# The int16 subtraction of key positions: four blocks of one head in place of one block of four heads

## The chip, the cores and the metric

One core of one Trainium2 chip runs the whole program. The metric is the time of one execution on the device in microseconds (us); the time of a kernel is the median of its runs. The profile is one further execution, recorded by the hardware profiler. Engine names as the profile has them: PE (TensorE, matrix multiplications; PEld its weight loads), DVE (VectorE), ACT (ScalarE), POOL (GpSimd), SP (SyncE).

## The reference, cut to what matters

128 sequences of 128 tokens pass through five layers: a token embedding with fusion, a state-space mixer, a product-key memory, an attention and a mixture of experts. The change lies in the memory. For each token and each of 8 heads, two sets of 64 keys are scored, the best 16 of either side are taken, and of the 256 sums of pairs the best 16 are kept and weighted by a softmax:

```python
sim = jnp.einsum('pbnhd,pkhd->pbnhk', q, pk_keys)
scores, idx = jax.lax.top_k(sim, PK_TOPK)
...
score = (scores[0][..., :, None] + scores[1][..., None, :]).reshape(b, n, HEADS, PK_TOPK * PK_TOPK)
final_scores, pk_idx = jax.lax.top_k(score, FINAL_TOPK)
...
k = jnp.einsum('bnhk,bnhkd->bnhd', kv_scores, keys_table[ind])
v = jnp.einsum('bnhk,bnhkd->bnhd', kv_scores, values_table[ind])
```

## The kernel before, in words

The tokens of one sequence stand on the 128 partitions. Four heads of the memory fetch their 16 rows per token from memory: POOL issues 64 indirect transfers per sequence (L554), ACT scales each row by its weight (L801), DVE adds them up (L1456, L1462, L1463). The other four heads (DENSE = 4) fetch nothing: their table lies in SBUF, and PE multiplies it with a weight for every one of 4096 pairs of keys. That is the dense loop of 32 units: matmuls L1057, L1061 and L1065, an exponential and a clipped difference on ACT (L781, L767), and eight f32 matmuls per unit (L1095).

For this loop DVE must say, for every key of every dense head and both sides, whether it is among the 16 best and up to which partner it counts. This is the last part of `select`, and the change lies in it. `marks` (128 x 2 x 4 x 16, int16; L1403 and L1405) holds for each side, head and rank 32 times the chosen key's number plus a count. `key_steps` (128 x 64 x 16, int16) holds 32 times the key's number, once per rank. Per side, L1410 subtracts the second from the first for all 4 heads, 64 keys and 16 ranks into `gaps` (4096 int16 elements per partition); L1413, L1416, L1418 and L1420 take the unsigned minimum over the 16 ranks by halving, and L1425 keeps it where it is under 32 and writes it as bf16 to `pieces`, which PE transposes with L1047 for the dense loop of the next round. `done()` (L1111) is a drain of DVE: it stands after the subtraction, ahead of L1413. None stands between the L1416 of the first side and the subtraction of the second.

The order of all work is written out by hand. One round advances five parts, each at another sequence: mixer three sequences ahead, select two, dense and sums one, after none. Every part is a generator that yields between its steps; `TICKS` gives each step a due time, and `weave` sorts the steps of an engine by it. An engine then runs its own order without change, and waits on semaphores where it needs another. The loop body holds four rounds, the whole run some 131.

The steps on DVE in the order in which a round has them around the change: the gates of the experts (L1541, which waits for ACT's L755, to L1550), the marks, the subtraction and the minima of both sides, L1425, then L1555 to L1564 of the experts, the last additions of the gathered heads (L1456), and L1444/L1445, which wait for `acc_ready`, that is for the last L1095 of PE's dense loop, and read its sums out of PSUM. After L1462 and L1463 PE can transpose the keys (L931). The next round on DVE begins with L1186, which waits for ACT to copy the scores.

Of the kernel before, what the change touches and what calls it, by code (L numbers as in the profile page):

```python
# [18 lines left out]
ALU = mybir.AluOpType  # L19
# [9 lines left out]
T = 128  # L29
# [5 lines left out]
HEADS, KEYS, TOP = 8, 64, 16  # L35
GROUPS = 2 * HEADS
DENSE = 4
# [96 lines left out]
def build_program(nc, tokens, params, feature_table, memory_table, out):  # L134
# [4 lines left out]
    with ctx:  # L139
        def sb(name, shape, dt=F32):  # L140
            return ctx.enter_context(nc.sbuf_tensor(name, shape, dt))
# [94 lines left out]
        key_steps = sb("key_steps", [T, KEYS, TOP], I16)  # L236
        marks = sb("marks", [T, 2, DENSE, TOP], I16)
# [15 lines left out]
        gaps = spare16[:, quarter:quarter + half].rearrange("p (h i r) -> p h i r", h=DENSE, i=KEYS)  # L253
# [852 lines left out]
        def _(dve):  # L1106
            V = nc.vector

            def done():

                dve.drain()  # L1111
# [190 lines left out]
            def select(n, turn, k):  # L1302
# [15 lines left out]
                for first, ranks, partners in CAND_BLOCKS:  # L1318
                    shape = [T, HEADS, ranks, partners]
# [5 lines left out]
                for row, rows_n, col, cols in row_blocks():  # L1325
                    shape = [T, GATHERED, rows_n, cols]
# [18 lines left out]
                for part, (first, some, rank, ranks, cands) in enumerate(  # L1345
# [3 lines left out]
                    shape = [T, some, ranks, cands]  # L1349
# [57 lines left out]
                done()  # L1407
                shape = [T, DENSE, KEYS, TOP]
                for side in range(2):
                    V.tensor_tensor(gaps, marks[:, side, :, :].unsqueeze(2).to_broadcast(shape),  # L1410
                                    key_steps[:, :, :].unsqueeze(1).to_broadcast(shape), ALU.subtract)
                    done()
                    V.tensor_tensor(best8.bitcast(U16), gaps[:, :, :, 0:8].bitcast(U16), gaps[:, :, :, 8:16].bitcast(U16), ALU.min)  # L1413
                    done()
                    yield
                    V.tensor_tensor(best4[side], best8[:, :, :, 0:4].bitcast(U16), best8[:, :, :, 4:8].bitcast(U16), ALU.min)  # L1416
# [48 lines left out]
            def after(n, turn, k):  # L1465
# [98 lines left out]
                V.tensor_tensor(h4[k][:, :], moe[:, :], h3[:, :], ALU.add).then_inc(h4_ready, 1)  # L1564

            each_sequence(dve, "DVE", mixer, select, dense, sums, after)


# [98 lines left out]
```

## Time and profile before

| | us |
|---|---|
| median of 3 runs | 13029.54 |
| the three runs | 13021.07, 13033.06, 13029.54 |
| profiled execution, its own time | 13034.83 |
| its span, first to last instruction | 13032.7 |

The mean granted TensorE clock of the profiled execution was 0.897 of full speed. The busy shares add up over stages with different limits, so they say which engines are full, not which one a given step waits for; for that the waits and the order of time within one round are read.

### The profile page before, as it was taken

To read this page: it belongs to the slowest core of one execution; us is meant where nothing else is said; L and a number is where in the kernel's file an instruction comes from. 1 tells how busy PE (TensorE), PEld (TensorE's weight loads), DVE (VectorE), ACT (ScalarE), POOL (GpSimd) and SP (SyncE) were. 2 spreads that over 40 slices of the span, in tenths; PEclk is the share of its full clock that TensorE was granted. 3 is DMA by queue.
4 is the path that set the end of the run, shared out by engine and by line. 5 is a ranking of instruction groups with operands and counts; after the bars stand their busy time and mean duration, and the time that the engine had idled before them with its cause. 6 is when DMAs were issued, how large, how long until landed. Compare 5 with 4: busy or idle time off the path is not lost.

```text
span 13032.7 us, 279503 instructions
## 1 busy us (share of the span) xinstructions
PE 10719.6 (82%) x65702; PEld 7942.2 (61%) x66850; DVE 10247.5 (79%) x48800; ACT 9979.8 (77%) x25732; POOL 8593.0 (66%) x8324
## 2 busy tenths in 40 slices
PE   3888888888888888888888888888888888888887
PEld 2666666666666666666666666666666666666665
DVE  4887887788888887887787777788778788887775
ACT  3777777777777777777777777777777777777776
POOL 3666666666666666666666666666666666666665
PEclk9898888899988998898889888899899899989988
DMA  4222232222222222322222222222222222222222
GB/s 61 65 59 60 59 64 57 58 62 64 58 59 65 60 58 60 64 59 58 59 64 58 58 58 65 59 58 60 64 58 59 63 62 58 59 65 59 58 59 49
DMA packets 397896, 783.76 MB, mean 60 GB/s; under 512 B 170544, under 2 KB 205488, under 8 KB 395952
## 3 DMA queue, kind: packets, MB, share of 16 engines
q0 software_dynamic: 268288, 547.36, 20.1%
q1 hardware_dynamic: 127920, 217.36, 7.8%
q8 instruction: 636, 10.42, 0.3%
q14 instruction: 1052, 8.62, 0.2%
HBM read 558.59 MB, written 4.19 MB: 43 GB/s over the span
## 4 chain that ended last, share of the span: by engine, by line
PE 56%; DVE 16%; ACT 11%; issue 10%; DVEq 4%; ACTq 2%; SPq 1%; POOL 0%; DMA 0%; another core or an unknown queue 0%; POOLq 0%
PE bank L1095 19%; PE bank L1065 9%; PE bank L1057 6%; ACT short L767 5%; PE bank L1061 4%; DVEq L1111 4%; DVE top_i L1192 3%; DVE picked L1190 3%; PE bank L911 2%; ACT kv L801 2%; DVE top_s L1196 2%; ACTq L592 2%; PE bank L955 2%; DVE top_s L1186 2%; PE bank L1031 1%
## 5 line engine op out<-in xcount | busy, mean ns | idle before, releaser
L554 POOL DMA_INDIRECT kv<-memory_table,rows x8192 | 8455.8, 1032 | 4166.4 <-issue 2471.7
L1095 PEld LDWEIGHTS bank<-table,wgt 128*128 128x128 f32 x32768 | 4415.0, 199 | 505.3 <-issue 68.0
L1095 PE MATMUL bank<-table,wgt 128*128 128x128 f32 x32768 | 4519.4, 283 | 0.0
L781 ACT ACTIVATE wgt<-bank 128x512 f32<-128x512 f32 x4096 | 2425.2, 592 | 1576.2 <-PE bank L1065 1565.5
L767 ACT ACTIVATE short<-bank,short_col 128x512 bf16<-128x512 f32 x4096 | 2789.5, 681 | 4.3 <-remote 4.3
L801 ACT ACTIVATE kv<-kv,weight 128x128 f32<-128x128 f32 x8192 | 2524.1, 397 | 2.6 <-DMA kv<-memory_table,rows 2.6
L1065 PE MATMUL bank<-short,push_down 128*128 128x512 bf16 x4093 | 1619.2, 396 | 625.9 <-ACT short L767 472.2
L1057 PE MATMUL bank<-tiles,pick_stair 128*128 128x512 bf16 x3968 | 1584.1, 399 | 0.9 <-ACT short L767 0.9
L1061 PE MATMUL bank<-tiles,pick_keys 128*128 128x512 bf16 x3079 | 1244.0, 404 | 304.4 <-ACT wgt L781 247.7
L1065 PEld LDWEIGHTS bank<-short,push_down 128*128 128x128 bf16 x4096 | 401.1, 98 | 1533.0 <-issue 1511.5
L1456 DVE TENSOR_TENSOR kv<-kv 128x1024 f32<-128x1024 f32 (+2 forms) x1536 | 1193.3, 777 | 34.7 <-ACT kv L801 2.6
L581 ACT ACT_TABLE_LOAD x513 | 658.2, 1283 | 128.0 <-PE bank L1065 90.9
L1061 PEld LDWEIGHTS bank<-tiles,pick_keys 128*128 128x128 bf16 x4096 | 441.5, 108 | 482.9 <-issue 452.5
L1410 DVE TENSOR_TENSOR picked<-marks,key_steps 128x4096 int16<-128x4096 int16 x256 | 586.0, 2289 | 9.5
L574 ACT ACTIVATE tiles<-bank 128x512 bf16<-128x512 f32 x512 | 287.6, 588 | 321.2 <-PE bank L1047 261.6
L1057 PEld LDWEIGHTS bank<-tiles,pick_stair 128*128 128x128 bf16 x4096 | 407.9, 100 | 138.8 <-issue 31.5
L948 PE MATMUL bank<-params_sb,sim 128*128 128x128 f32 x1024 | 248.4, 424 | 289.4 <-ACT sim L688 289.4
L1186 DVE MAX8 top_s<-scores 128x8 f32<-128x64 f32 x2048 | 272.1, 210 | 246.5 <-ACT scores L574 246.5
L688 ACT ACTIVATE sim<-sim,nmax 128x128 f32<-128x128 f32 x1024 | 395.9, 388 | 36.3 <-DVE nmax L1474 27.6
L948 PEld LDWEIGHTS bank<-params_sb,sim 128*128 128x128 f32 x1024 | 200.8, 224 | 335.7 <-issue 335.7
L1200 DVE FIND_INDEX8 top_i<-top_s,picked 128x8 uint32<-128x64 f32 x2048 | 401.4, 219 | 0.0
L1192 DVE FIND_INDEX8 top_i<-top_s,scores 128x8 uint32<-128x64 f32 x2048 | 400.7, 220 | 0.0
(277 smaller groups left out, 17570.0 us busy)
## 6 DMA issues: line engine op xcount, KB each, us to landing
kv<-memory_table,rows POOLq DMA_INDIRECT x8192
tiles<-tiles SPq DMA_DIRECT2D x384, 256.0 KB
tiles<-tiles SPq DMA_DIRECT2D x256, 192.0 KB
tiles<-tiles SPq DMA_DIRECT2D x256, 128.0 KB
tiles<-tiles SPq DMA_DIRECT2D x256, 64.0 KB
table<-memory_table SPq DMA_DIRECT2D x32, 256.0 KB, 16.3
out<-h SPq DMA_DIRECT2D x128, 32.0 KB
feat<-feature_table,feat_idx POOLq DMA_INDIRECT x128, 3.3
```

The lines of the kernel that those rows point to most:

```text
L554: pool.indirect_dma_start(kv[:, h, t, :], None, memory_table, bass.IndirectOffsetOnAxis(rows[k][:, h, t:t + 1], 0)).then_inc(kv_landed[h], 16)
L581: nc.scalar.preload_act_table_set(name)
L767: return nc.scalar.activation(short[:, :], ps_d[:, :], ACT.Relu, bias=short_col[:, :], scale=-1.0)
L781: nc.scalar.activation(wgt[u % 2][:, :, :].rearrange("p h t -> p (h t)"), ps_s[:, :], ACT.Exp).then_inc(wgt_ready, 1)
L801: ins = nc.scalar.activation(kv[:, h, t, :], kv[:, h, t, :], ACT.Copy, scale=weight[k][:, h, t:t + 1])
L1057: mm(ps_d[:, :], pick_stair[:, half, :], tiles[:, shift, block, :], start=True, stop=True).then_inc(sum_ready, 1)
L1061: mm(ps_s[:, :], pick_keys[:, half, :], tiles[:, shift, block, :], start=True, stop=False)
L1065: mm(ps_s[:, :], push_down[:, :], short[:, :], start=False, stop=True).then_inc(unit_ready, 1)
L1095: ins = mm(ps_acc[:, h * T:(h + 1) * T], wgt[u % 2][:, h, :], table[:, h, unit_of(u)[3], :], start=(u == 0 and h == 0), stop=(u == UNITS - ...
L1192: V.max_index(places[:, g, 0:8], tops[:, g, 0:8], values[:, g, :])
L1410: V.tensor_tensor(gaps, marks[:, side, :, :].unsqueeze(2).to_broadcast(shape), key_steps[:, :, :].unsqueeze(1).to_broadcast(shape), ALU.su ...
L1456: V.tensor_tensor(kv[:, h, 0:left, :].rearrange("p k d -> p (k d)"), kv[:, h, 0:left, :].rearrange("p k d -> p (k d)"), kv[:, h, left:2 * ...
```

## The change

The subtraction of a side is no longer one instruction over 4 heads x 64 keys x 16 ranks (4096 elements per partition), but a Python loop of four instructions over 64 keys x 16 ranks (1024 elements) each, one for each head. They write the four parts of the same `gaps`, stand in the same step, and the drain follows the fourth.

```diff
                 shape = [T, DENSE, KEYS, TOP]
                 for side in range(2):
-                    V.tensor_tensor(gaps, marks[:, side, :, :].unsqueeze(2).to_broadcast(shape),
-                                    key_steps[:, :, :].unsqueeze(1).to_broadcast(shape), ALU.subtract)
+                    for h in range(DENSE):
+                        V.tensor_tensor(gaps[:, h, :, :], marks[:, side, h, :].unsqueeze(1).to_broadcast([T, KEYS, TOP]),
+                                        key_steps[:, :, :], ALU.subtract)
                     done()
```

## Rows read from the trace of the kernel before

**Rows 1.** The page: span, busy time by engine, the chain by engine.

```profile
span 13032.7 us, 279503 instructions
...
PE 10719.6 (82%) x65702; PEld 7942.2 (61%) x66850; DVE 10247.5 (79%) x48800; ACT 9979.8 (77%) x25732; POOL 8593.0 (66%) x8324
...
PE 56%; DVE 16%; ACT 11%; issue 10%; DVEq 4%; ACTq 2%; SPq 1%; POOL 0%; DMA 0%; another core or an unknown queue 0%; POOLq 0%
```

**Rows 2.** Timeline of DVE, end of one round: start, duration, instruction, idle before it.

```profile
6092.16 0.15 DVE L1541 TENSOR_SCALAR rw<-rw 128x1 f32<-128x1 f32 x1 [7.38 <-ACT rw L755]
...
6094.02 2.29 DVE L1410 TENSOR_TENSOR picked<-marks,key_steps 128x4096 int16<-128x4096 int16 x1
6096.39 1.23 DVE L1413 TENSOR_TENSOR picked<-picked 128x2048 uint16<-128x2048 uint16 x1
6097.69 0.69 DVE L1416 TENSOR_TENSOR picked<-picked 128x1024 uint16<-128x1024 uint16 x1
6098.30 2.29 DVE L1410 TENSOR_TENSOR picked<-marks,key_steps 128x4096 int16<-128x4096 int16 x1
...
6102.73 0.69 DVE L1418 TENSOR_TENSOR picked<-picked 128x1024 uint16<-128x1024 uint16 x1
6103.50 0.69 DVE L1420 TENSOR_TENSOR picked<-picked 128x512 uint16<-128x512 uint16 x1
6104.26 0.76 DVE L1425 SCALAR_TENSOR_TENSOR pieces<-picked 128x256 bf16<-128x256 uint16 x2
...
6106.77 1.19 DVE L1456 TENSOR_TENSOR kv<-kv 128x512 f32<-128x512 f32 x2
6108.92 0.28 DVE L1444 TENSOR_SCALAR kk<-bank,einv 128x64 f32<-128x64 f32 x1 [0.96 <-PE bank L1095]
```

**Rows 3.** Waits over the whole span: who waited for whom, us in total, times, longest.

```profile
POOL kv L554 <- DVE rows L1358: 1691.4, 125, 46.9
...
DVE kk L1444 <- PE bank L1095: 130.5, 128, 12.4
...
PE bank L931 <- DVE vv L1463: 31.9, 98, 1.1
...
ACT tiles L574 <- DMA kv<-memory_table,rows: 24.5, 1, 24.5
...
PE bank L1047 <- DVE pieces L1425: 13.9, 1, 13.9
```

**Rows 4.** Timeline of DVE: L1444 in four rounds that follow each other.

```profile
1512.31 0.28 DVE L1444 TENSOR_SCALAR kk<-bank,einv 128x64 f32<-128x64 f32 x1 [0.98 <-PE bank L1095]
...
1611.28 0.28 DVE L1444 TENSOR_SCALAR kk<-bank,einv 128x64 f32<-128x64 f32 x1 [1.03 <-PE bank L1095]
...
1714.21 0.28 DVE L1444 TENSOR_SCALAR kk<-bank,einv 128x64 f32<-128x64 f32 x1 [0.92 <-PE bank L1095]
...
1812.39 0.29 DVE L1444 TENSOR_SCALAR kk<-bank,einv 128x64 f32<-128x64 f32 x1 [0.52 <-PE bank L1095]
```

**Rows 5.** Timeline of PE, the round of rows 2: the first transpose of the pieces.

```profile
6108.62 0.61 PE L1047 MATMUL bank<-ident_b,pieces 128*128 128x128 bf16 x8
```

**Rows 6.** One line's instructions: durations in ns (shortest/median/longest), first and last start.

```profile
L1410 DVE TENSOR_TENSOR picked<-marks,key_steps x256: 2282/2290/2366, 204.6 to 12881.5; 128x4096 int16<-128x4096 int16 x128
...
L1413 DVE TENSOR_TENSOR picked<-picked x256: 1224/1226/1227, 207.0 to 12883.8; 128x2048 uint16<-128x2048 uint16 x128
...
L554 POOL DMA_INDIRECT kv<-memory_table,rows x8192: 938/944/2982, 194.7 to 12941.2; - x200
```

**Rows 7.** Timeline of POOL beside the two subtractions of rows 2.

```profile
6093.38 0.95 POOL L554 DMA_INDIRECT kv<-memory_table,rows  x1 [0.30 <-issue]
6094.63 2.51 POOL L554 DMA_INDIRECT kv<-memory_table,rows  x1 [0.30 <-issue]
...
6098.74 2.67 POOL L554 DMA_INDIRECT kv<-memory_table,rows  x1 [0.30 <-issue]
```

**Rows 8.** Groups of DVE by shape: count, busy us, mean ns, idle before.

```profile
L1456 DVE TENSOR_TENSOR kv<-kv 128x1024 f32<-128x1024 f32 x512 | 624.2, 1219 | 5.8 <-ACT kv L801 2.6
```

## The prediction

> **What bounds the kernel now.** I read the page first. No engine is full: PE is busy for 82% of the span, DVE for 79%, ACT for 77%, POOL for 66% [rows 1]. The chain that ended last goes over PE for 56% and over DVE for 16%, so there are stages in which DVE sets the pace, and the question is whether the changed step lies in one. The page cannot say that; the order of time within a round can. I took one round and followed DVE from the last wait ahead of the subtraction to the first wait behind it [rows 2]. It waits for ACT at L1541, at 6092.16, and from there runs without a wait that counts, through the marks, both subtractions, the minima, L1425 and the experts' sum, to the end of the second L1456 at 6107.96. There it has nothing left to do: L1444 starts at 6108.92, after 0.96 us of idle time that ended with PE's last L1095. So this stretch has a beginning that ACT sets, an end that PE sets, and a spare 0.96 us between.
>
> Then the waits over the whole span, to see whether that round is the rule. DVE waited for L1095 ahead of L1444 in each of 128 rounds, 130.5 us together, 12.4 us of it once [rows 3]. Without that one, (130.5 - 12.4) / 127 = 0.93 us per round. The mean may hide rounds without a reserve, so I looked at four rounds in succession, which is one body of the loop: 0.98, 1.03, 0.92 and 0.52 us [rows 4]. The last is the tight one; it is the number that the added cost has to be held against.
>
> The other reader of this stretch is PE, which transposes the pieces. L1425 ends at 6105.02 [rows 2], L1047 starts at 6108.62 [rows 5]: 3.60 us of reserve. Only once in the whole run did PE wait for DVE there, for 13.9 us [rows 3], when the pipeline was still filling.
>
> **The change, part by part.** Removed: two subtractions per round of 4096 elements, each 2.29 us [rows 2] with a median of 2290 ns over 256 [rows 6]. Added: eight of 1024 elements. No step changes its place, no DMA and no semaphore wait is added, and the drain behind the subtraction stays single. What changes is the length of the DVE stretch alone.
>
> *One piece.* The trace has no subtraction of 1024 int16 elements, but it has L1416 and L1418, which also take two 16-bit operands from SBUF, at 1024 elements: 0.69 us each [rows 2]. The elements themselves cost the same as before: from 1024 elements to the 2048 of L1413 the time grows by 1.23 - 0.69 = 0.54 us [rows 2], and the old subtraction is that four times, 2.14, plus some 0.15 us. This 0.15 us is the fixed part, and it is all that can grow.
>
> *Four pieces behind each other.* How much of the fixed part is paid again depends on whether the next piece may start before the last has ended. Rows 2 hold exactly this case: L1416 starts at 6097.69, takes 0.69, and the next side's L1410, with no drain between, starts at 6098.30, so 0.61 us from start to start. That is an overlap of 0.08 us. Four pieces are then 3 x 0.61 + 0.69 = 2.52 us, against 2.29: +0.23 us per side, +0.46 us per round, and 128 x 0.46 = 59 us of DVE time over the run.
>
> *The bounds.* The lower end is 0: all repeated starts hidden. Below it lies nothing, as two 16-bit operands from SBUF go no faster than 1024 elements in 0.54 us in any of these rows, and time won here would only lengthen the wait at L1444. The upper end of the start cost is that of a drained row: L1418 to L1420 is 6102.73 to 6103.50, 0.77 us from start to start for a drained instruction of 0.69. Four pieces would be 3 x 0.77 + 0.69 = 3.00 us, +0.71 per side, +1.42 per round. I take 0.46, because L1416 ahead of L1410 is the same engine, element size, operand count and place, without a drain, as the pieces are; 1.42 stays as a rival.
>
> **What hides it.** The 0.46 us are paid by the wait at L1444: 0.98, 1.03 and 0.92 become some 0.5, and 0.52 becomes 0.06. If that cover were gone, every further tenth would reach L1444, then L1463, for which PE's L931 already waits, 31.9 us in 98 rounds [rows 3], so it would go on to the path nearly in full. What is queued behind the longer stretch on DVE is L1425 (cover 3.60 us), the experts' sum with the transfer of the output, and L1456, L1462 and L1463, after which POOL may fill a slot of the gathered rows again. POOL has time: it waited for new row numbers for 1691.4 us in 125 rounds, 13.5 us each [rows 3].
>
> *POOL beside DVE.* A gather takes 944 ns in the median [rows 6], but the two that start during a subtraction took 2.51 and 2.67 us [rows 7]: they ran on until 0.83 and 0.82 us after its end. So POOL suffers from DVE. Does DVE suffer from POOL? The gather of 6093.38 was still running when the subtraction started at 6094.02 [rows 2, 7], and that took 2.29 as the others. L1413 started at 6096.39, in the middle of the stretched gather, and over all 256 its duration is 1224 to 1227 ns [rows 6]. DVE pays nothing, and I set this term at 0. The Trainium skill, page "SBUF — State Buffer", section "SBUF: two separate sides", has it otherwise: VectorE and GpSimd share a port pair as an exclusive lock, and whoever starts first holds it for the whole instruction. By that rule a gather that slips in between two pieces would stop DVE; L1413's 1227 ns at most, behind a waiting gather, do not show it, and it is one of the rivals.
>
> **The sum.** On the path: +0.46 us once, in the round at the start in which PE waits for L1425; 0 in the rounds of the loop; 0 at the end, where L1444 waits 12.4 us. The profiled execution took 13034.83 us, with a span of 13032.7; changed, 13035.3. It stands 5.3 us above the median of the runs, so for the median 13029.5 + 0.5 = 13030.
>
> The Trainium skill, page "VectorE: DVE Perf Modes", section on the TRN2 errata, speaks against the change: many small tiles pay the fixed cost once each, and its table has 58 cycles at 0.96 GHz for it. An estimate from that page is 6 x 60 ns = 0.36 us per round, 46 us over the run if nothing hid it; the trace puts 0.46 in its place and shows the wait that takes it up.
>
> **The rivals.**
>
> *The pieces do not overlap (slower).* At the drained spacing the stretch grows by 1.42 us. It decides as soon as the growth passes the wait at L1444: 0.52 in one round of four, some 0.98 in the others. The excess over 0.98, 1.03, 0.92 and 0.52 is 0.44, 0.39, 0.50 and 0.90, 0.56 in the mean, x 127 = 71 us: 13101, or less where a later wait takes up part of it. For it: the pieces read and write one and the same two tiles. Against it: so do L1416 and L1410, which overlap [rows 2].
>
> *A gather gets in between (slower).* If POOL took its turn between two pieces, and DVE then waited for a whole gather of 0.94 us, once per side, the stretch would grow by 0.46 + 1.88 = 2.34 us; less 0.93 of cover, 1.41 x 127 = 179 us: 13209. Against it: L1413's constant duration [rows 6].
>
> *The pieces lose their rate (slower).* A 1024-element addition of f32, one element at a time, takes 1219 ns [rows 8]. At that price a side is 3 x 1.14 + 1.22 = 4.64 us, a round +4.70, less 0.93 of cover 3.77 x 127 = 479 us: 13509. For it: the operands are described anew. Against it: the innermost run stays 16 elements side by side on all three operands, and L1416 keeps the rate with runs of four.
>
> *POOL gains (faster).* Shorter instructions might let the stretched gathers end sooner, by up to 1.6 us each. That reaches the end only where someone waits for gathered rows; the largest such wait is 24.5 us, once [rows 3]. All of it gone would give 13005, at the edge of what counts as faster below.
>
> That the change does not do what it says is the first bound: with all starts hidden nothing grows, and the time is the same 13030.
>
> **How the numbers follow.** The forecast, covered cost, gets 0.86: the price and the cover are both measured next to where they are needed. Pieces without overlap 0.05, the gather between 0.03, the lost rate 0.02, POOL's gain 0.04. What a measurement of this kernel can tell from no change is some 0.2%, 26 us. The three rivals above it make slower 0.10; POOL's gain lies on the bound, so half of it counts as faster, 0.02, and same is 0.86 + 0.02 = 0.88. The range holds the forecast: below, the runs spread by 12 us, and 13010 leaves some more; above, the tight rounds might have no cover at all: 0.46 x 32 = 15 us on 13030 and the runs' own spread of some 10, 13055. Left out are the three slower rivals and POOL's gain, 0.14 together.
>
> **What would show it.** In the profile after: 1024 instructions on the changed line at some 0.69 us, starts 0.61 us apart; from the first piece to the drain 2.52 us; the idle time at L1444 down from 130.5 us to some 72 with 128 rounds still waiting; DVE busy up by some 59 us; L1413 unchanged; span within 26 us. I am wrong if pieces are 0.77 apart or longer than 0.7 us, if L1444 no longer waits for L1095 in the tight rounds and L931's wait for L1463 grows, or if DVE waits between pieces while a gather runs.

## The result and the profile after

The changed kernel takes 12961.39 us in the median of 4 runs (12951.61 to 12970.02), the kernel before 13031.17 (4 runs, 13021.07 to 13033.06). The ratio is 0.995, with a 95% interval of 0.9935 to 0.9965: 70 us faster, where no change was forecast.

The page after, span and busy time by engine, answers to [rows 1]:

```profile
span 12967.8 us, 281419 instructions
...
PE 10832.4 (84%) x66850; PEld 7880.1 (61%) x66850; DVE 10310.5 (80%) x49568; ACT 9988.2 (77%) x25732; POOL 8317.2 (64%) x8324
```

DVE has 768 instructions and 63 us of work more, as forecast (59), and the span is 65 us shorter all the same. The extra time went in where it should. (PE's totals can't be compared: in [rows 1] 65702 matmul records stand for 66850.) Timeline of DVE, the round that answers to [rows 2]; lines behind the change are one higher, L1410 is L1411, L1444 is L1445:

```profile
6054.23 0.15 DVE L1542 TENSOR_SCALAR rw<-rw 128x1 f32<-128x1 f32 x1 [1.12 <-ACT rw L755]
...
6056.12 2.57 DVE L1411 TENSOR_TENSOR picked<-marks,key_steps 128x1024 int16<-128x1024 int16 x4
6058.77 1.23 DVE L1414 TENSOR_TENSOR picked<-picked 128x2048 uint16<-128x2048 uint16 x1
6060.07 0.69 DVE L1417 TENSOR_TENSOR picked<-picked 128x1024 uint16<-128x1024 uint16 x1
6060.68 2.53 DVE L1411 TENSOR_TENSOR picked<-marks,key_steps 128x1024 int16<-128x1024 int16 x4
6063.28 1.22 DVE L1414 TENSOR_TENSOR picked<-picked 128x2048 uint16<-128x2048 uint16 x1
...
6066.47 0.69 DVE L1421 TENSOR_TENSOR picked<-picked 128x512 uint16<-128x512 uint16 x1 [0.43 <-issue]
...
6069.84 1.18 DVE L1457 TENSOR_TENSOR kv<-kv 128x512 f32<-128x512 f32 x2
6071.25 0.28 DVE L1445 TENSOR_SCALAR kk<-bank,einv 128x64 f32<-128x64 f32 x1 [0.24 <-issue]
```

Four pieces take 2.57 and 2.53 us instead of 2.29. L1445 no longer waits for PE in this round. One row is new, and it matters below: 0.43 us of idle time ahead of L1421, for which no releaser is shown ("issue").

The waits of the whole span after (us in total, times, longest), against [rows 3]:

```profile
POOL kv L554 <- DVE rows L1358: 1894.5, 125, 46.9
...
DVE kk L1445 <- PE bank L1095: 59.1, 102, 12.4
...
PE bank L931 <- DVE vv L1464: 38.4, 97, 1.1
...
ACT tiles L574 <- DMA kv<-memory_table,rows: 22.5, 1, 22.5
...
PE bank L1047 <- DVE pieces L1426: 14.3, 1, 14.3
```

The cover at L1445 went from 130.5 to 59.1 us, and in 26 rounds it is used up; L931 waits 6.5 us longer in all. These 71.4 us are no gain: a wait that DVE's 63 us of added work fills makes nothing earlier. No other wait in this list shrank by more than 2 us. POOL's gathers beside the subtraction did get shorter, 0.94 to 1.07 us where [rows 7] have 2.51 and 2.67; the two of 1.59 us start during L1414, not during a piece:

```profile
6057.97 0.95 POOL L554 DMA_INDIRECT kv<-memory_table,rows  x1 [0.30 <-issue]
6059.22 1.59 POOL L554 DMA_INDIRECT kv<-memory_table,rows  x1 [0.30 <-issue]
6061.12 1.07 POOL L554 DMA_INDIRECT kv<-memory_table,rows  x1 [0.30 <-issue]
6062.49 0.94 POOL L554 DMA_INDIRECT kv<-memory_table,rows  x1 [0.30 <-issue]
6063.73 1.59 POOL L554 DMA_INDIRECT kv<-memory_table,rows  x1 [0.30 <-issue]
```

Over the run, the gathers that start during a subtraction take 2.66 us in the median before (257 of them) and 0.94 during a piece after (512); those that start during the minimum behind it (L1413, now L1414) take 1.00 before and 1.59 after (256 each). POOL's gathers are busy for 8194.7 us after and 8455.8 before, 261 us less, but its wait for row numbers grew from 1691.4 to 1894.5: most of it is waited away at once.

**Where the 70 us are.** I measured the rounds from one first L1186 to the next and sorted them by their place in the loop body. Before, the four kinds last 98.12, 99.23, 102.03 and 100.29 us in the mean; after, 97.98, 99.36, 102.05 and 98.02. Three of four are unchanged (299.38 against 299.39 together). The last kind, called the first round below because most of it is the first round that the loop body lists, lost 2.27 us, and 31 bodies x 2.27 = 70 us. Before, its rounds are of two sorts: 10 of 29 last 104 us, the others 97.9 in the median. After, one of 29 is of the long sort.

A long round before and a short one after are the same to 0.01 us from their start up to L1358. Timeline of the kernel before, long round:

```profile
2076.51 0.94 PE L1012 MATMUL bank<-x_t,params_sb 65*128 65x128 f32 x6
...
2077.08 0.20 DVE L1358 CAST rows<-row_f 128x64 uint32<-128x64 f32 x1
...
2080.13 0.22 DVE L1122 SCALAR_TENSOR_TENSOR newton_mixer<-guess_mixer,minus_half_mixer 128x1 f32<-128x1 f32 x1 [1.15 <-ACT guess_mixer L593]
...
2081.13 0.27 PE L906 MATMUL bank<-params_sb,x 128*64 128x128 f32 x1 [1.24 <-DVE x L1135]
...
2082.51 3.77 PE L911 MATMUL bank<-w_scores,x_new 64*128 64x512 f32 x4
```

And of the changed kernel, the same stretch:

```profile
1668.46 0.94 PE L1012 MATMUL bank<-x_t,params_sb 65*128 65x128 f32 x6
...
1669.37 0.19 DVE L1358 CAST rows<-row_f 128x64 uint32<-128x64 f32 x1 [0.43 <-issue]
...
1671.87 0.22 DVE L1122 SCALAR_TENSOR_TENSOR newton_mixer<-guess_mixer,minus_half_mixer 128x1 f32<-128x1 f32 x1 [0.59 <-ACT guess_mixer L593]
...
1672.86 0.27 PE L906 MATMUL bank<-params_sb,x 128*64 128x128 f32 x1 [1.03 <-DVE x L1135]
...
1674.24 1.98 PE L911 MATMUL bank<-w_scores,x_new 64*128 64x512 f32 x4
```

Two things are to be seen. First, a pause on DVE (0.43 us of idle time where 0.07 is usual) has moved: after, it stands ahead of L1358, before, inside the idle time ahead of L1122. There it made the normalized x (L1135) late, so that PE waited 1.24 us ahead of L906 instead of 1.03: counted from L1012, L906 starts 4.62 us later before and 4.40 after. Second, the four L911 behind it take 3.77 us before and 1.98 after. That is PE's clock. The view by windows for the 14 us from L906 on, in four loop bodies in succession (columns: start and end, length, busy time of each engine, granted clock, DMA); before:

```profile
1279.72:1293.72 14.00, 14.00 (x40) 9.05 (x41) 11.24 (x46) 6.39 (x21) 10.65 (x12) 0.53 0.24 50
1683.23:1697.23 14.00, 13.50 (x77) 9.39 (x78) 11.48 (x46) 10.10 (x28) 10.88 (x11) 1.00 0.23 53
2081.13:2095.13 14.00, 14.00 (x43) 9.15 (x44) 11.25 (x46) 6.59 (x21) 10.65 (x11) 0.55 0.21 50
2484.40:2498.40 14.00, 14.00 (x41) 9.05 (x42) 11.25 (x46) 6.60 (x21) 10.65 (x12) 0.53 0.25 51
```

After:

```profile
1277.34:1291.34 14.00, 13.72 (x78) 9.39 (x78) 11.47 (x46) 10.36 (x28) 10.80 (x11) 1.00 0.28 54
1672.86:1686.86 14.00, 13.72 (x78) 9.39 (x78) 11.47 (x46) 10.36 (x29) 10.81 (x11) 1.00 0.26 54
2068.79:2082.79 14.00, 13.72 (x78) 9.39 (x78) 11.48 (x46) 10.36 (x28) 10.81 (x11) 1.00 0.24 54
2465.39:2479.39 14.00, 13.72 (x78) 9.39 (x78) 11.47 (x46) 10.36 (x28) 10.81 (x11) 1.00 0.26 54
```

Where the clock fell to its lower level (1.2 of 2.4 GHz, a mean of 0.53 to 0.55 of the stretch), PE got through 40 to 43 matmuls in the 14 us; where it didn't, 77 or 78. In what follows a *fall* is a drop of the granted clock within 2 us of L906 in this round, counted over the 29 loop bodies in the middle of the run: 10 before, 1 after. Before, the long rounds are those with a fall, without exception. In the other three kinds of round of the kernel before, PE waits 0.89 to 0.91 us in the median ahead of L906, and none of their 87 falls.

The pause has a regular place. In the kernel before, from the start into the first pass of the loop, the DVE instructions behind such a pause have the numbers 319, 447, 959, 1343, 1471, 1727 and 2623, all of them 63 more than a multiple of 128; in later passes distances of 768 and 896 recur, and after the change of 128, 256, 640 and 768. Number 1983, also 63 more than such a multiple, is L1122 of the first round before, where the wait for ACT hides it, and L1358 after, where it shows. So it can come at every 128th recorded instruction, drains included. It doesn't show at each: 191, 575 and 1087, inside runs of instructions without a drain between them, have no idle time, while five of the seven named above follow right behind a drain. It comes at the same steps in every pass. Two lines with what ended the idle time ahead of them (us in total, times): L1219 of the kernel before, and L1358 of the one after:

```profile
L1219 DVE TENSOR_TENSOR tmp<-tmp,params_sb x128: 224/226/227, 107.2 to 12724.3; 128x64 f32<-128x64 f32 x128
...
  issue: 13.5, 31
```

```profile
L1358 DVE CAST rows<-row_f x128: 194/195/196, 194.9 to 12786.9; 128x64 uint32<-128x64 f32 x128
...
  issue: 13.2, 31
```

Each runs in 128 rounds and idles without a releaser in 31, once per pass through the loop, 0.43 us each, 0.35 beyond their usual gap of 0.07 (the expectations below put the pause at 0.40). Before, L1358 has no such idle time at all. The split adds 6 instructions per `select`; three selects stand ahead of the first loop body, and 18 instructions further on the pause meets L1358 instead of L1122, 18 steps earlier. L1358 is a better place: a part of what it delays is covered, as ACT is still busy with L767 when the variance for L591 is ready: counted from L1012, L591 starts 0.14 us later after than before, not 0.35. That agrees with PE's wait, which is 0.89 us in the rounds without a pause there, 0.35 more before and 0.14 more after.

The Trainium skill, page "Runtime: NRT & Kernel Launch", section "Instruction fetch mechanics", has the instructions of an engine refilled in blocks of 256 and the crossing of a block mostly hidden. The trace differs in part: multiples of 128, and where a step stands behind a drain, 0.35 us. That these pauses are that refill is not shown by any run here.

### The profile page after: what moved, and what is told of

It reads as the page before. It is cut to its first block, busy times and chain, and to the rows that moved or that the text cites. A ratio compares the mean times of both kernels' runs of the same rounds, so it can differ in the third digit from the quotient of the medians.

```text
span 12967.8 us, 281419 instructions
## 1 busy us (share of the span) xinstructions
PE 10832.4 (84%) x66850; PEld 7880.1 (61%) x66850; DVE 10310.5 (80%) x49568; ACT 9988.2 (77%) x25732; POOL 8317.2 (64%) x8324
## 4 chain that ended last, share of the span: by engine, by line
PE 62%; DVE 15%; ACT 8%; issue 8%; DVEq 4%; ACTq 2%; SPq 1%; POOL 0%; DMA 0%; POOLq 0%
PE bank L1095 23%; PE bank L1065 9%; PE bank L1057 6%; PE bank L1061 6%; DVEq L1111 4%; ACT short L767 3%; DVE top_i L1192 2%; DVE picked L1190 2%; PE bank L911 2%; PE bank L955 2%; DVE top_s L1186 2%; ACT kv L801 2%; DVE top_s L1196 2%; ACTq L592 1%; ACT wgt L781 1%
## 5 line engine op out<-in xcount | busy, mean ns | idle before, releaser
L554 POOL DMA_INDIRECT kv<-memory_table,rows x8192 | 8194.7, 1000 | 4370.9 <-issue 2473.3
L767 ACT ACTIVATE short<-bank,short_col 128x512 bf16<-128x512 f32 x4096 | 2789.5, 681 | 4.3 <-PE bank L1057 4.3
L1061 PE MATMUL bank<-tiles,pick_keys 128*128 128x512 bf16 x4096 | 1631.6, 398 | 289.7 <-ACT wgt L781 260.7
L1057 PE MATMUL bank<-tiles,pick_stair 128*128 128x512 bf16 x4096 | 1658.6, 405 | 0.0
L1411 DVE TENSOR_TENSOR picked<-marks,key_steps 128x1024 int16<-128x1024 int16 x1024 | 651.7, 697 | 20.4 <-issue 13.2
L1186 DVE MAX8 top_s<-scores 128x8 f32<-128x64 f32 x2048 | 272.0, 210 | 242.4 <-ACT scores L574 242.4
L850 PE MATMUL bank<-ig_t,params_sb 128*128 128x128 f32 x256 | 98.1, 485 | 362.8 <-ACT visit_t L574 362.8
```

Source lines behind the costliest of these rows:

```text
L554: pool.indirect_dma_start(kv[:, h, t, :], None, memory_table, bass.IndirectOffsetOnAxis(rows[k][:, h, t:t + 1], 0)).then_inc(kv_landed[h], 16)
L767: return nc.scalar.activation(short[:, :], ps_d[:, :], ACT.Relu, bias=short_col[:, :], scale=-1.0)
L1057: mm(ps_d[:, :], pick_stair[:, half, :], tiles[:, shift, block, :], start=True, stop=True).then_inc(sum_ready, 1)
L1061: mm(ps_s[:, :], pick_keys[:, half, :], tiles[:, shift, block, :], start=True, stop=False)
L1411: V.tensor_tensor(gaps[:, h, :, :], marks[:, side, h, :].unsqueeze(1).to_broadcast([T, KEYS, TOP]), key_steps[:, :, :], ALU.subtract)
```

## The experiments

The theory: the split itself is worth nothing; its 18 extra instructions move the pause off L1122, x comes earlier, and PE's clock falls less often. The rivals: the shorter subtractions help (POOL, or the work beside them); or the longer stretch shifts the rounds against each other. All kernels are the kernel before with the edit shown, except where "after" is named. They ran on more than one chip (the kernel before took 13029.6 us in the median beside the 18 drains, the 110, the three and the first six transposes, 13008.64 beside the next four, 13018.42 beside the last three), so ratios to the kernel before on the same chip are compared.

**18 drains ahead of everything, subtraction unsplit**

```diff
             ins.then_inc(consts_done, 1)
+            for _ in range(18):
+                dve.drain()
```

> The kernel before, its subtraction unsplit, with 18 drains more on DVE at its very start, where it waits for the parameters; nothing in the loop is changed. The 18 are what the split puts in front of the loop body. Theory (place of the pause): DVE pauses 0.40 us at every 128th instruction of its program; in the kernel before one pause falls on L1122 in the first round of the loop body, ahead of the transpose L906 for which PE waits, and the split moved it 18 instructions up to L1358, where it is hidden. Then 18 drains do the same: about 12,965 us, 0.5% under the kernel before, the pause of the first round on L1358, low-clock stretches fewer, the subtraction still 2.29 us. Rival (the stretch itself: pieces longer by 0.4 us a round, or the gathers shortened beside them): nothing of that is here, so 13,030 us.

Measured: 12953.71 us (12948.89 to 12970.2) against 13029.6, ratio 0.9948 (0.9931 to 0.9965), the whole gain without the change. The timeline of DVE and PE in one first round:

```profile
1668.37 0.20 DVE L1360 CAST rows<-row_f 128x64 uint32<-128x64 f32 x1 [0.43 <-issue]
...
1671.87 0.27 PE L906 MATMUL bank<-params_sb,x 128*64 128x128 f32 x1 [1.03 <-DVE x L1135]
```

L1360 is L1358 here: pause and wait are those of the changed kernel, with 2 falls of 29. The drains run once, before the first token; what they do in the loop is to shift the numbering.

**The changed kernel with 110 drains in front**: 18 + 110 = 128, so the pause is back on L1122.

```diff
+            for _ in range(110):
+                dve.drain()
```

> The kernel after, its subtraction split, with 110 drains more on DVE at its very start, so that 18 + 110 = 128 instructions stand ahead of the first round's steps and the pause falls on L1122 again. Theory (place of the pause): the gain is gone, about 13,030 us, the rounds of some 104 us are back. Rival (the stretch itself or the gathers): the gain stays, 12,961 us.

Measured: 12989.1 (10 runs, 12978.27 to 13026.33), 0.9975 (0.9964 to 0.9986). In the profiled run, the longest of the ten, PE waits 1.24 us again and 13 of 29 rounds fall. Pause, wait and falls came back with the split in place, but in the median only half of the time.

**Three more drains behind each subtraction**: as many instructions as the split, at the same place, with no piece cut.

```diff
                     done()
+                    for _ in range(3):
+                        done()
```

> The kernel before with the subtraction unsplit, and three more drains behind each of the two: as many instructions on DVE as with the split, at the same places of the loop, in all four rounds of the body. Theory (place of the pause): as the kernel after, about 12,961 us, with the pauses on the same steps as there. Rival (shorter gathers beside the pieces): the gathers are as long as before, so 13,030 us. It does not tell the place from the length of the stretch, as the drains lengthen it too; the 18 drains at the start do that.

Measured: 12993.76 (12964.03 to 13005.8), 0.9966 (0.9951 to 0.9981). The pauses stand at the same steps as after and PE waits 1.03 us, yet 7 of 29 rounds fall in the profiled run, which is the longest of the five. In the median half of the gain is missing, though the interval overlaps with that of the split: the place of the pause isn't all that decides about the falls.

**Six transposes of a constant on PE ahead of its wait for x** (results overwritten unread), so that PE works in most of that wait, with the pause left on L1122.

```diff
+                for _ in range(6):
+                    nc.tensor.transpose(B[0:D, 192:192 + T], par("ident")[:, 0:D], ident)
                 pe.wait_ge(params_landed, 16)
                 pe.wait_ge(x2_ready, n)
```

> The kernel before, the pause where it was, with six transposes of a constant into an unread part of a free bank on PE, ahead of its wait for the transpose L906, so that PE works for some 0.6 us of the 1.24 us for which it waits there. Theory (the pause costs by PE's clock alone): the low-clock stretch that begins at L911 in that round goes away, the rounds of 104 us become some 98, about 12,965 us or less, with the pause still on L1122. Rival (the pause costs by the later L906 itself): no gain, 13,030 us or more, since the six add work to PE in every round.

Measured: 12947.54 (12942.94 to 12948.1), 0.9939 (0.9922 to 0.9955). Timeline of one such round (lines are two higher: L1124 is L1122, L908 is L906), then the windows behind L908:

```profile
2071.07 0.22 DVE L1124 SCALAR_TENSOR_TENSOR newton_mixer<-guess_mixer,minus_half_mixer 128x1 f32<-128x1 f32 x1 [1.16 <-ACT guess_mixer L593]
...
2072.07 0.27 PE L908 MATMUL bank<-params_sb,x 128*64 128x128 f32 x1 [0.59 <-DVE x L1137]
```

```profile
1676.07:1690.07 14.00, 13.71 (x78) 9.39 (x78) 11.26 (x46) 10.10 (x28) 10.65 (x11) 1.00 0.22 52
2072.07:2086.07 14.00, 13.72 (x78) 9.39 (x78) 11.25 (x46) 10.11 (x28) 10.65 (x11) 1.00 0.21 51
```

The pause and the late x are as before the change, PE stands idle for 0.59 us instead of 1.24, and none of 29 rounds falls. Work that nobody reads made the kernel faster. The six stand in all four kinds of round: in the order used above the means change by +1.64, -1.14, -0.77 and -2.69 us. The first three nearly cancel, so the first round's 2.69 us make the gain; in the kind that grew, the clock now falls later than 2 us behind L908 in 22 of 29 rounds, before the change behind L906 in none.

**The same six, with the split, and with the 18 drains**

> The kernel after, split, with the six transposes ahead of PE's wait for L906. Theory (pause and clock): the split has nothing left to give where PE stays busy, so as the kernel before with the six, 12,948 us, give or take 12. Rival (the split gains by itself, by its pieces or by the gathers): 70 us less than that, 12,878 us.

> The kernel before, unsplit, with the 18 drains at the start and the six transposes: the pause is off L1122 and PE is busy. Theory (the pause costs by PE's clock alone): as the kernel before with the six alone, 12,948 us, give or take 12. Rival (the pause also costs by the later L906): the 18 drains gain again, some 0.2 us in one round of four and what hangs on it, under 12,935 us.

Measured: 12948.7 us (12935.2 to 12964.72), 0.995 (0.9931 to 0.9969), with the split; 12918.25 us (12914.58 to 12931.61), 0.9934 (0.9914 to 0.9954), with the drains; no falls in either. Once PE idles less there (0.37 us in both), neither adds a gain to the 0.9939 that these intervals could tell. The time with the drains lies under the 12,935 us named for the rival, but that bound was set from a kernel before of 13029.6 us; against the 13008.64 beside this run the gain is 0.0005 more than with the six alone, so the rival is neither shown nor out. On one chip the split is 30 us longer than the drains, with no run of one in the range of the other: beside a busy PE its longer stretch seems to cost, and where is not shown.

**Six there, and twelve ahead of the two other long waits of PE**

```diff
+                for _ in range(12):
+                    nc.tensor.transpose(B[0:D, 192:192 + T], par("ident")[:, 0:D], ident)
                 pe.wait_ge(params_landed, 16)
                 pe.wait_ge(featT_taken, n)
```

The same twelve stand ahead of the wait for `prob_ready`.

> The kernel before with the six transposes ahead of the wait for L906, and twelve more of the same ahead of each of two longer waits of PE at the beginning of a round: the one for L850 (2.60 us in a round of the kernel with the six) and the one for L948 (2.24 us). Theory (PE's clock falls after it has waited, and a busy PE keeps it): the low-clock stretch at the beginning of the round, some 17 us in each, gets shorter, and the rounds with it; an estimate of 2 us a round from the PE work that ends it gives 12,950 - 250 = 12,700 us. Rival (DVE and ACT set the pace there, or the transposes get in the way of the matmuls behind them): no gain or a loss, 12,950 us or more.

Measured: 12926.87, 0.9936 (0.9916 to 0.9956). The mean granted clock rose to 0.948, and the time at the lower level is 1347 us of the span, where the kernel before has 2689 and the one with the six alone 2322; but the ratio stayed that of the six alone. A miss: where these 975 us were taken away, a faster PE brought the end no nearer.

**64 drains**, which puts the pause half a turn away from either place.

```diff
+            for _ in range(64):
+                dve.drain()
```

> The kernel before, unsplit, with 64 drains more on DVE at its very start, so that every pause of DVE stands 64 instructions further up. Theory (place of the pause): off L1122, so about 12,955 us as with 18, unless a pause falls on another step for which PE waits. Rival (18 was a lucky place, what counts is how the rounds lie): anything between 12,950 and 13,030 us.

Measured: 12990.17 (10 runs), 0.9984 (0.9973 to 0.9996). PE waits only 0.89 us in that round and none of 29 falls, but two of the other kinds of round are 0.6 us longer than in the kernel before, with the pauses now at other steps of theirs. A miss for "no falls, so fast": that pauses cost elsewhere too is likely, and not shown.

**The lateness put back by hand.** On the kernel with 18 drains, one or two additions of a single column, each with a drain, in the first round of the loop body only; L1292 writes that column again.

```diff
+                for _ in range(1 if not isinstance(n, int) and first_round(turn) else 0):
+                    V.tensor_tensor(h1_new[:, 0:1], A[:, 128:129], h0s[:, 0:1], ALU.add)
+                    done()
                 V.tensor_tensor(h1_new[:, :], A[:, 128:128 + D], h0s[:, :], ALU.add)
```

> The kernel with 18 drains at the start of DVE (0.9948 of the time before, unsplit subtraction, pause hidden at L1358), and in the first round of the loop body one addition of one column ahead of L1292's, with a drain: some 0.2 us that put back by hand the lateness of x that the pause caused, at no other place. The extra column is written again by L1292 itself, so nothing else changes. Theory (the lateness of x ahead of L906, and the longer wait of PE there, lets the clock fall in that round): PE's wait before L906 in that round back from 1.03 to some 1.2 us, the 104-us rounds return in 8 to 14 of 29, the ratio rises to between 0.997 and 1.000. Rival (it is the place of the pauses in the program, or the order of rounds, not this wait): 2 or 3 of 29, ratio 0.995 as without the addition; 0.2 us x 32 = 6 us, 0.0005, is all that the delay itself could cost.

> As the last, with two such additions, some 0.4 us. Theory: PE's wait before L906 some 1.4 us in that round, the fall in at least as many rounds as with one addition (10 to 29 of 29), ratio 0.998 or more, up to 1.002 if every round has it (32 x 6.3 = 200 us over the 0.9948 would be 1.010 at the very most). Rival: 2 or 3 of 29, ratio 0.995 to 0.996.

Measured: with one, 13092.64 us (13079.24 to 13097.76), ratio 1.0063 (1.0049 to 1.0078); with two, 13052.78 (13035.8 to 13101.97, the profiled one at 13081.75), 1.003 (1.0017 to 1.0044). L906 with one addition, then with two:

```profile
2885.15 0.27 PE L906 MATMUL bank<-params_sb,x 128*64 128x128 f32 x1 [1.26 <-DVE x L1141]
```

```profile
2486.91 0.27 PE L906 MATMUL bank<-params_sb,x 128*64 128x128 f32 x1 [1.49 <-DVE x L1141]
```

The windows behind L906 with two additions, four bodies in succession:

```profile
2486.91:2500.91 14.00, 14.00 (x41) 9.04 (x42) 11.35 (x46) 6.81 (x21) 10.73 (x11) 0.53 0.24 51
2890.09:2904.09 14.00, 14.00 (x40) 9.04 (x41) 11.35 (x46) 6.52 (x21) 10.73 (x11) 0.52 0.24 51
3292.54:3306.54 14.00, 14.00 (x41) 9.04 (x42) 11.34 (x46) 6.72 (x22) 10.74 (x11) 0.53 0.23 51
3695.76:3709.76 14.00, 13.50 (x77) 9.39 (x78) 11.35 (x46) 10.36 (x28) 10.74 (x11) 1.00 0.21 52
```

With the pause left at L1358, 0.2 us on DVE in one round of four brings 14 falls of 29, and twice that 17, against 2 without. The delays themselves come to 31 x 0.23 = 7 us and 31 x 0.46 = 14; the ratio rose by 0.0115 and 0.0082, 150 and 107 us. The rival that had no part for this wait is out. The sizes are not what the theory gave: one addition costs more than expected (also 0.7 us in the third kind of round), and the second, with more falls, less. Two reasons can be named. The profiled runs of the two take nearly the same time, 13079.24 and 13081.75 us, and the second lies 29 us above its median, so its 17 falls need not be those of a median run. And the two or four instructions added to the body move the pauses behind them as well: by the lines of the kernel before, one that shows at L1555 with the 18 drains alone is not seen there with one addition, and with two it shows at L1425. What that is worth was not measured.

**Two additions and the six transposes**

> The last kernel (18 drains, two additions) with six transposes of a constant on PE ahead of its wait for x, so that PE is at work in most of that wait; their results are overwritten unread. Theory: the lateness stays, but without the longer wait of PE there is no fall (0 of 29), ratio 0.993 to 0.9945, as the same transposes gave with the pause (0.9939) and without (0.9934); plus at most 0.4 us x 32 = 13 us for the lateness itself. Rival (lateness costs time by itself, through the chain over L906, L1300 and L911): the ratio stays where the last kernel has it.

Measured: 13003.02 (12991.36 to 13011.28), 0.9986 (0.9975 to 0.9997). x is as late as in the last kernel, PE idles 0.84 us instead of 1.49 ahead of it, and no fall follows within 2 us in any of 29. The kernel that differs by the two additions alone is the one with 18 drains and the six (0.9934); from 1.003 to there half came back, not all. A miss in size: the first rounds last 98.46 us in the mean against 97.64 there, so the lateness costs by itself too, or by later falls (five of 29 rounds have one some 6.3 us behind L908). The other three kinds last 98.39, 99.46 and 102.31 us against 99.46, 97.72 and 101.05, 1.93 us more together. That is the larger part of the 85 us between the two kernels, and no run shows its cause.

The longer PE stands idle ahead of L906 in that round, the more falls:

| kernel | PE idle ahead of L906, us | falls of 29 | ratio |
|---|---|---|---|
| six transposes | 0.59 | 0 | 0.9939 |
| two additions, six transposes | 0.84 | 0 | 0.9986 |
| 64 drains | 0.89 | 0 | 0.9984 |
| after (the split) | 1.02 | 1 | 0.995 |
| 18 drains | 1.03 | 2 | 0.9948 |
| three more drains | 1.03 | 7 | 0.9966 |
| before | 1.24 | 10 | 1 |
| the split, 110 drains | 1.24 | 13 | 0.9975 |
| 18 drains, one addition | 1.26 | 14 | 1.0063 |
| 18 drains, two additions | 1.49 | 17 | 1.003 |

The counts are of one profiled run each, the ratios of all runs; with three drains, 110 and 64 the profiled run is the longest of its kernel. The best ratios (0.9934 to 0.9939) are those with PE kept at work, but their intervals overlap with that of the split.

## Why the prediction was wrong

**The pieces, their number and their price:** right. 1024 instructions with a median of 686 ns (0.69 forecast), starts 602 ns apart in the median (0.61), 2.53 us for four in the median (2.52), DVE's busy time up by 63 us (59). On the way to it one product is off: four times 0.54 is 2.16 us, not 2.14, which leaves 0.13 and not 0.15 as the fixed part; the price doesn't hang on it.

**The cover:** right in what it was for, off in size. The wait at L1445 fell to 59.1 us (72 forecast), and it is gone in 26 rounds, where I had all 128 still waiting; L931 waits 6.5 us longer in all, the sign of being wrong that I had named. Three of four kinds of round together kept their length to 0.01 us, so nothing of the 59 us reached the end there.

**DVE beside POOL:** right for DVE. L1414 takes 1225 ns in the median as before, and the longest of 1024 pieces 741, so no gather held one up by its length. The rule of the Trainium skill, page "SBUF — State Buffer", section "SBUF: two separate sides", which for a DVE instruction with two SBUF inputs holds only beside a GpSimd instruction that reads SBUF, is not seen at work on DVE; a gather that ends 0.83 us after the subtraction during which it started [rows 2, 7] is what it would give on POOL's side, but beside a piece a gather takes its usual 0.94. **POOL's gain:** 261 us came off the gathers, more than I gave it, but 203 us went into POOL's wait for row numbers, and the one wait for gathered rows only went from 24.5 to 22.5 us.

**What failed** is the step "What changes is the length of the DVE stretch alone", and with it the sum's "0 in the rounds of the loop". The change also adds 768 instructions, 18 of them ahead of the loop, and moves every later DVE instruction against the pauses. I had read the stretch around the edit and no other, and PE's clock, 0.897 in the mean, had no term in the sum. The runs show in its place: pause off L1122, x 0.2 us earlier in one round of four, PE idle 1.03 instead of 1.24 us, 9 falls fewer in 29 rounds. At 104.0 against 97.9 us a fall costs 6.1; 9/29 x 6.1 = 1.9, and the short rounds are another 0.2 us shorter, 2.1 of the 2.27 us measured. None of the rivals had this mechanism; the one on the faster side had another and a smaller gain.

**What stays open.** Which of the rounds with an equal wait fall and which don't: 10 of 29 at 1.24 us before, 7 of 29 with three more drains at 1.03. Where the round lies in time may decide, and no run here sets that alone. It would also explain why 110 drains gave back only half of the time; that is argued and not shown. Open too is what the other kinds of round, which these edits lengthen or shorten by up to 1.6 us, owe to the pauses and what to the clock.

## What to carry to other kernels

A change that adds or removes instructions on an engine moves all that follows on it; when the time moves and the edited stretch doesn't explain it, sort the rounds by their place in the loop body, and lay a long and a short one side by side until the first row that differs. Before such a gain is credited to an edit, pad the engine with as many drains in front of the loop and leave the edit out: here that gave the whole gain. Where PE's idle gap decides about its clock in a stretch that PE ends, filling the gap with throw-away matmuls can do as much as shaving the work that it waits for: here it left no fall right behind the wait in any of five kernels, but in three of them the clock then often fell in another kind of round, so the whole time has to be measured.

## What the runs showed of the hardware that was not expected

DVE pauses for 0.35 us at fixed steps of the loop, at each of them 31 times in 31 passes; the steps lie multiples of 128 instructions apart, drains counted, and not every multiple shows a pause. In the first round of the body PE's granted clock fell to 1.2 GHz right behind its wait for x in 10 of 29 passes, and 0.22 us less of idle time left 1; a fall cost the round 6.1 us. The Trainium skill, page "TensorE: Matmul & The Clock Gate", section "Part 1: The HAM clock gate", has that clock follow how busy PE has been lately; the six transposes, which do no useful work, agree: 10 falls with 1.24 us idle, none with 0.59. Bringing the time at the lower level from 2322 us, with the six transposes, down to 1347 was worth nothing more. A gather of POOL that starts during one of DVE's 1024-element pieces took 0.94 us in the median, during the 2048-element minimum behind them 1.59, during one 4096-element subtraction 2.66.
